# A scan over chunks: both score groups at the head of a chunk, and masks that wait for both

## What was changed

In the list of TensorE the scores of group 1 move from the middle of the chunk to its head, right behind the scores of group 0. Both score stages wait for the same count of masks, that of the chunks before. On VectorE each mask waits until the scores of both groups are there, and also until attend of the chunk before has read the masked scores of its own group.

```diff
--- before.py
+++ after.py
@@ -1230,7 +1230,8 @@
 
             def mask(g, q):
                 def f(n, j):
-                    dve.wait_ge(at_ready, 2 * NQ * n + 2 * q + g + 1)
+                    dve.wait_ge(at_ready, 2 * NQ * n + 2 * q + 2)
+                    ready(dve, o_ready[g], NQ * n + q)
                     v.tensor_tensor(at[:, g, :, :].rearrange("p (h r) i -> p r h i", r=2),
                                     banks[:, 6:8, 2 * W * g:2 * W * g + 2 * W].rearrange("p r (h i) -> p r h i", h=2),
                                     bc(bc(causal[:, :], 2, 1), 2, 1), ALU.mult).then_inc(at_taken, 1)
@@ -1345,7 +1346,7 @@
                     if g == 0 and q == 0:
                         pe.wait_ge(qk_in[j % 2], (n - j % 2) * 32 + 64)
                         pe.wait_ge(gathered, 4 * n + 4)
-                    ready(pe, at_taken, 2 * NQ * n + 2 * q + g)
+                    ready(pe, at_taken, 2 * NQ * n + 2 * q)
                     pe.sem_inc(fence_pe, 1)
                     for hp in range(2):
                         at_c = 2 * W * g + W * hp
@@ -1429,9 +1430,9 @@
             stages = []
             for q in range(NQ):
                 late, p = int(q == 0), (q - 1) % NQ
-                stages += [(0, weigh(0, q)), (0, keys(0, q)), (late, queries(1, p)), (late, grow(1, p)), (late, attend(1, p)),
+                stages += [(0, weigh(0, q)), (0, weigh(1, q)), (0, keys(0, q)), (late, queries(1, p)), (late, grow(1, p)), (late, attend(1, p)),
                            (0, solve(0, q)),
-                           (0, weigh(1, q)), (0, keys(1, q)), (0, queries(0, q)), (0, grow(0, q)), (0, attend(0, q)),
+                           (0, keys(1, q)), (0, queries(0, q)), (0, grow(0, q)), (0, attend(0, q)),
                            (0, solve(1, q))]
             pipeline(pe, N, stages, ways=4)
```

## The computation

```python
def step(S, xs):
    qi, ki, ui, wi = xs
    attn = qi @ jnp.swapaxes(ki, -1, -2) * lower_incl
    ui2 = ui - wi @ S
    oi = qi @ S + attn @ ui2
    return (S + jnp.swapaxes(ki, -1, -2) @ ui2, oi)
S0 = jnp.zeros((b, h, dk, dv), q.dtype)
S, outs = jax.lax.scan(step, S0, (mv(q), mv(k), mv(u), mv(w)))
...
xn = _layernorm(x, axis=-1)
x = x + _L0_attn_ref(xn, ...) + _L0_ffn_ref(xn, L0_ffn_w_gate, L0_ffn_w_up, L0_ffn_w_down)
```

## The kernel as it stood

| what | value |
|---|---|
| median of 3 runs | 4258.03 us (4256.5 to 4259.74) |
| the profiled execution | 4255.57 us, span 4254.1 us |
| masks of the scan, first and last start | 2745.3 and 3316.0 us, 128 of them |
| 2745 to 3323 us: TensorE busy | 554.13 us |
| 2745 to 3323 us: VectorE busy | 337.39 us |
| 2745 to 3323 us: ScalarE busy | 169.58 us |
| 2745 to 3323 us: GpSimd busy | 176.31 us |
| 2745 to 3323 us: granted TensorE clock | 0.97 of full speed |

### Its profile

The page is one execution under the profiler, slowest core; times in us unless marked ns, Lnnn a source line. Parts: engine busy times, 40 slices in busy tenths (PEclk is TensorE's granted clock), DMA queues, the critical chain, the costliest instruction groups (busy, mean ns, idle before and its releaser), DMA issues. The chain is left out here.

```text
span 4254.1 us, 80607 instructions
## 1 busy us (share of the span) xinstructions
PE 3667.0 (86%) x23906; PEld 2490.1 (59%) x23906; DVE 3223.2 (76%) x8576; ACT 2030.9 (48%) x4556; POOL 1133.3 (27%) x1655
## 2 busy tenths in 40 slices
PE   1899999999998988888888598699999688888887
PEld 0566666666664444444444598688888455545554
DVE  2788888888886877877777699278634588888885
ACT  1454444444444545445445243222233477777774
POOL 0344444444441000000000000233322133333333
PEclk9999999999999888888888799799999777777777
DMA  9111111111111434434434899657766444444441
GB/s 211 52 58 56 57 57 57 57 57 57 57 57 44 114 100 110 111 102 110 111 103 118 218 295 315 191 147 180 174 167 170 140 135 132 137 131 130 136 144 40
DMA packets 743203, 514.48 MB, mean 121 GB/s; under 512 B 363656, under 2 KB 694560, under 8 KB 739872
## 3 DMA queue, kind: packets, MB, share of 16 engines
q1 hardware_dynamic: 728592, 480.41, 40.7%
q0 software_dynamic: 9600, 29.37, 2.0%
q10 hardware_dynamic: 4752, 1.50, 0.2%
HBM read 306.77 MB, written 221.12 MB: 124 GB/s over the span
## 5 line engine op out<-in xcount | busy, mean ns | idle before, releaser
L621 PE MATMUL banks<-wgu,f_xT 128*128 128x352 f32 x2048 | 642.7, 467 | 27.2 <-ACT f_xT L565 23.6
L854 PE MATMUL banks<-p_xT,wqkv 128*128 128x512 f32 x768 | 427.1, 685 | 129.4 <-DMA p_xT<-xnT_d 129.3
L621 PEld LDWEIGHTS banks<-wgu,f_xT 128*128 128x128 f32 x2048 | 380.4, 191 | 252.0 <-issue 59.7
L639 PE MATMUL banks<-wd,f_hT 128*128 128x256 f32 (+1 forms) x1536 | 377.5, 387 | 2.6 <-ACT f_hT L589 2.6
L1065 PE MATMUL banks<-l_win,l_band 128*64 128x64 f32 x4096 | 301.2, 335 | 62.2 <-DMA l_band<-bands_d 42.7
L639 PEld LDWEIGHTS banks<-wd,f_hT 128*128 128x128 f32 (+1 forms) x1536 | 280.7, 189 | 98.7 <-issue 42.5
L1065 PEld LDWEIGHTS banks<-l_win,l_band 128*64 128x64 f32 x4096 | 299.4, 168 | 64.0 <-issue 62.5
L854 PEld LDWEIGHTS banks<-p_xT,wqkv 128*128 128x128 f32 x768 | 149.8, 217 | 256.4 <-issue 233.1
L742 DVE SCALAR_TENSOR_TENSOR p_y<-p_u,taps,p_y 128x512 f32<-128x512 f32 x384 | 288.6, 752 | 13.6
L594 ACT COPY f_dn<-banks 128x256 f32<-128x256 f32 x128 | 47.7, 373 | 517.1 <-PE banks L639 517.1
L1003 POOL DMA_DIRECT2D wgu<-gram_d x12 | 6.4, 533 | 1056.8 <-POOLq L408 1054.8
(11 more groups left out here) (226 smaller groups left out, 8392.1 us busy)
## 6 DMA issues: line engine op xcount, KB each, us to landing
qkT_d<-p_qk SPq DMA_DIRECT2D x32, 1024.0 KB, 4.4
loc_d<-l_loc SPq DMA_DIRECT2D x16, 2048.0 KB, 13.0
s_qk<-qkT_d SPq DMA_DIRECT2D x64, 512.0 KB, 6.4
m_X<-loc_d SPq DMA_DIRECT2D x64, 512.0 KB, 6.6
bands_d<-taps_d SPq DMA_DIRECT2D x4, 4096.0 KB, 38.8
f_x<-in_hidden_states SPq DMA_DIRECT2D x128, 128.0 KB, 2.1
xnT_d<-f_xT SPq DMA_DIRECT2D x128, 128.0 KB, 1.8
f_keep<-in_hidden_states SPq DMA_DIRECT2D x128, 128.0 KB, 2.0
```

The lines of the kernel that those rows point to most:

```text
L621: ins = t.matmul(psum[2 + 2 * m + half][:, 0:GH], xT[:, b, 2 + k, :], c["wgu"][:, k, at:at + GH], start=k == 0, stop=k == 1)
L639: ins = t.matmul(psum[1][:, 0:D], hT[0:w, b, k, :], c["wd"][0:w, k, :], start=k == 0, stop=k == 5)
L854: ins = t.matmul(psum[i % 2][:, :], c["wqkv"][:, k, i // 2, (i % 2) * P:(i % 2 + 1) * P], xT[:, b, k, :], start=k == 0, stop=k == 1)
```

## On the chip

Run time went up by 1.2%.

The changed kernel takes 4312.88 us (median of 6 runs, 4300.88 to 4323.9) against 4259.09 us before (6 runs): a ratio of 1.0117, 95% interval 1.0094 to 1.0141, so slower by about 50 us. The profiled execution took 4311.86 us, its span is 4310.4 us, 56.3 us more than the traced span of before. From the start of the first score to the start of the last matmul of the scan TensorE took 628.7 us against 578.2: 50.5 us more, nearly all of it. (The scan also began 5.1 us later, behind stages that the change leaves alone.)

What follows compares the result with a forecast made beforehand. The prediction took TensorE to bound the scan. Waits for u (+13 us) and scores run back to back (-9 us) summed to +4 us, less about 1, giving 4261 us, range 4249 to 4273.

Steps and rivals of the forecast that it cites:

- TensorE sets the pace: In the scan, TensorE was taken as the limit: busy for the whole 60 us of a steady stretch.
- 0.14 us a chunk: Scan, two score groups of one tile shape back to back: second follows after 0.51 us instead of 0.65; 9 us over 64 chunks.
- TensorE waits 0.2 us, once a chunk: Group 0's queries, no longer behind group 1's scores, wait for ScalarE's copy of u; 13 us in all.
- The masks are off the path: VectorE's first mask starts half a microsecond later, but its results are needed over a microsecond after; the second can start earlier.
- The strongest way to a slower end: Keys of group 1, directly behind the solve, also wait for copies of o and S: another 0.15 us a chunk, 4271 us.
- The work stays the same; only its order on TensorE and the waits of VectorE change: Premise for the scan of 64 chunks of two groups: unchanged work, so only order and waits were counted.
- The sum is +13 - 9 = +4 us: Whole scan: 13 us of waiting for u minus 9 us saved on scores, less about 1: 4261 us.

## Looking back

### Why the prediction was wrong

It forecast 4261 us in a range of 4249 to 4273, practically no change; the kernel took 4312.88 us, some 50 us more than before (ratio 1.0117).

- "TensorE sets the pace": right; in a steady chunk it still does.
- "0.14 us a chunk" saved by scores back to back: the mechanism was right; two score groups took 0.65 us each before and take 1.09 us together now, 0.21 us less.
- "TensorE waits 0.2 us, once a chunk" for the copy of u: right; keys with queries take 1.27 us instead of 1.08.
- "The masks are off the path": right; TensorE waited 3.1 us for r in a long stretch of the scan, before 3.7. That the second mask would spare much isn't seen.
- The strongest way to a slower end, copies of o and S that hold the keys for another 0.15 us a chunk: it didn't happen; the steady chunk takes 8.47 us, 8.48 before.
- The step that failed is the one that made these terms the whole: "The work stays the same; only its order on TensorE and the waits of VectorE change", and with it "The sum is +13 - 9 = +4 us". For a steady chunk the sum was near, since gain and wait cancel (8.47 us against 8.48). But the supply of TensorE with instructions had no term, as if it came free in any order. It did not: idle time for which the profile shows no releaser rose from 5.0 to 28.3 us in the scan, and half clock came on top.

The main cause: TensorE runs out of instructions. They come in blocks of 256, and in the changed kernel the fetch of the next block begins on average 3.94 us after TensorE has entered the one before, instead of 2.04; over about 4.6 us the block can come too late. In three rounds of its loop TensorE stopped 13 times at such borders for 15.1 us, before not once, and the scan had 93.7 us at half clock against 35.7. The scan took 50.5 us more; longer idle stretches make 20 of these, and half clock about 21 by an estimate from the matmuls done in it. The other 9 or so are not explained.

What makes the fetches late is the place that the scores of group 1 left, behind the solve of group 0. Moving these scores in the old kernel from there to just ahead of the solve, and nothing else, brought such a delay (3.75 us) and stops (10), at a ratio of 1.0123, of which some 21 us were a longer chunk. Putting half of them back there in the changed kernel cut the ratio from 1.0117 to 1.0056. That the scores of both groups standing together add to it was not tested alone. The wait for u is not it: with u made late by two small copies TensorE waited 0.26 us a chunk in the old order and paid about just that, a ratio of 1.0035. Nor is it an unlucky place of the borders: half a block of extra instructions ahead of the scan left the ratios at 1.0136 and 0.9999. The scan's loads matter as well: with a fraction of them the changed kernel stood at 1.0033 and the old one at 1.0011, so most of the loss needs both, the new order and the full loads. But the difference of 2 us in delay between the two orders remained.

Open is why the place behind the solve matters to the moment at which a fetch begins. The traces show when the packets start, not what asks for them.

Before the result the old profile had a sign: its page counts 133 instruction packets of 2.18 MB, and the only stops of its scan without a releaser, 2.4 and 2.6 us, were those at the turn of the loop, each ending 2.9 to 3.0 us after an instruction packet had begun.

### What to carry to other kernels

Where TensorE is busy throughout with many small matmuls, a sum over one steady chunk can come out even while the program loses: look for idle time for which the profile shows no releaser ("issue") in the middle of a group, check whether it recurs at the same instructions in each round of a loop, and compare the steady period with the mean. A group of matmuls that seems only to fill a wait can be what keeps the instruction supply in time, so moving it deserves a run even if its time is fully accounted for.

### What the runs showed of the hardware

- A block of 256 instructions came as one packet of 16384 bytes, which took 0.9 to 1.8 us in the scan of the changed kernel; where TensorE stood for it, it went on 2.3 to 2.9 us after the packet's start. At the turn of the loop it stood 2.2 to 3.1 us in the kernels before and after the change.
- The fetch of the next block does not start when TensorE enters a block: the mean delay ranged from 1.26 us (old order, the scan loading a fraction of its data) to 3.94 (new order, full loads). Once it was 6.8 us, though no other transfer had moved for the last 3.8 of them.
- Order and loads add up in that delay: the new order made 1.9 us with full loads and 2.0 with a fraction of them, the loads 0.8 us in the old order and 0.6 in the new one.
- In the changed kernel, stops of 1 to 1.6 us were followed by half clock (1.2 of 2.4 GHz) in some cases, within 3 us of 3106.48 and 3161.43 us, and not in others, those that ended at 3091.14 and 3240.38.
